# Three bf16 parts of a fetched row, added in PSUM instead of on VectorE

## The diff under test

The three matmuls of the parts, of `width` columns each, add up in the same PSUM columns in place of one matmul of three times the width; ScalarE copies the sum once for all 4 rows, straight into the gathered rows. The SBUF buffer `fetched` and the two additions of VectorE are gone. ScalarE now waits for `rows_free` (the gathered buffer is released) before it copies, and VectorE waits for the copy only before the first row that comes from it.

```diff
-        fetched_ps = [[bank[b + j] for j in range(kp)] for b, kp in zip((4, 0), KP)]
+        fetched_ps = [psum[:, b * 512:(b + kp) * 512].rearrange("p (j w) -> p j w", j=kp) for b, kp in zip((4, 0), KP)]
...
                                 for j in range(KP[s]):
-                                    last = nc.tensor.matmul(fetched_ps[s][j][:, 0:PARTS * width],
-                                                            node_hot[g][:, b, j * P:(j + 1) * P],
-                                                            parts[:, t, :, 0:width],
-                                                            start=t == 0, stop=t == TILES - 1)
+                                    for c in range(PARTS):
+                                        last = nc.tensor.matmul(fetched_ps[s][:, j, 0:width],
+                                                                node_hot[g][:, b, j * P:(j + 1) * P],
+                                                                parts[:, t, c, 0:width], start=t == 0 and c == 0,
+                                                                stop=t == TILES - 1 and c == PARTS - 1)
...
                     act.wait_ge(node_hot_used, n * HOT_GROUPS + 2 * HOT_GROUPS)
-                    act.wait_ge(fetched_summed, n + 1)
-                    for j in range(KP[s]):
-                        last = nc.scalar.activation(fetched[:, j, 0:PARTS * width], fetched_ps[s][j][:, 0:PARTS * width],
-                                                    ACT.Copy)
-                    last.then_inc(fetched_copied, 1)
                     if ahead:
                         load_ids(order, i + 1, s)
+                    act.wait_ge(rows_free, n + 1)
+                    nc.scalar.activation(gathered[s][:, KG[s]:K, 0:width], fetched_ps[s][:, :, 0:width], ACT.Copy)\
+                        .then_inc(fetched_copied, 1)
...
-                    dve.wait_ge(fetched_copied, n + 1 + RING)
-                    rows = gathered[s][:, KG[s]:K, 0:width]
-                    part = lambda c: fetched[:, 0:KP[s], c * width:(c + 1) * width]
-                    step(v.tensor_tensor(rows, part(0), part(1), ALU.add))
-                    step(v.tensor_tensor(rows, rows, part(2), ALU.add))
-                    dve.sem_inc(fetched_summed, 1)
                     wait_rows(0)
...
                     if message:
                         wait_rows(1)
+                        dve.wait_ge(fetched_copied, n + 1 + RING)
                         message(m, s, fill)
...
                         if k == GATHERS[s][1][0] and not message:
                             wait_rows(1)
+                        if k == KG[s] and not message:
+                            dve.wait_ge(fetched_copied, n + 1 + RING)
```

More of the change, by code:

```diff
@@ L189, in build @@
         parts = take([TILES, PARTS, WIDE], BF16)
-        fetched = take([max(KP), PARTS * WIDE])
         take = carver(region[:])
@@ L455, in build @@
         fetched_copied = sem("fetched_copied")
-        fetched_summed = sem("fetched_summed")
         elu_input = sem("elu_input")
@@ L1544, in scan_edges @@
                 with dve.Fori(0, LOOPS - 1) as i:
-                    step.enter(i, RING * (K + 3 + (8 if message else 0)))
+                    step.enter(i, RING * (K + 1 + (8 if message else 0)))
                     for s in range(RING):
@@ L1660, in _ @@
             with dve.Fori(0, ROUNDS - 1) as r:
-                step.enter(r, 1 + CHUNKS * (K + 3) + 2 + 5 * NTG)
+                step.enter(r, 1 + CHUNKS * (K + 1) + 2 + 5 * NTG)
                 scan_edges(r + P_MAX, 1, ALU.max, limit)
```

## The program it belongs to

```python
def _max_agg_conv(x, src, dst, W, b, n_nodes):
    h = jnp.einsum('nd,od->no', x, W) + b
    m = jax.ops.segment_max(h[src], dst, num_segments=n_nodes)
    return jnp.where(jnp.isneginf(m), 0.0, m)
...
    msg = attention[:, :, None] * Wh[dst]
    h_prime = jnp.zeros_like(Wh).at[src].add(msg)
```

## Baseline

| | |
|---|---|
| time, median of 3 runs | 7080.9 us (7080.41 to 7087.52) |
| time of the profiled execution | 7083.32 us |
| its span in the profile | 7081.5 us |
| granted clock of TensorE, mean | 0.92 |
| busy: TensorE matmuls, VectorE, GpSimd | 5857.1, 5481.0, 4720.9 us |
| busy: ScalarE, weight loads | 1242.6, 3594.0 us |
| the one-hot matmuls of the passes (L817) | 4559.2 us, 27600 matmuls of 327 ns |
| the two additions of the parts (L1505, L1506) | 191.0 and 192.9 us, 276 of each |
| the copies from PSUM (L1066) | 454.3 us, 1104 of them |

### Its profile

How to read it: one execution, slowest core, us unless ns; L and a number is a source line. 1 busy time by engine, 2 the same in 40 slices (tenths; PEclk the granted TensorE clock), 3 DMA queues, 4 the chain that set the end, 5 groups by cost and what they waited for, 6 DMA issues and landing times.

```text
span 7081.5 us, 128398 instructions
## 1 busy us (share of the span) xinstructions
PE 5857.1 (83%) x37821; PEld 3594.0 (51%) x37822; DVE 5481.0 (77%) x16478; ACT 1242.6 (18%) x2469; POOL 4720.9 (67%) x4568
## 2 busy tenths in 40 slices
PE   2784558669999399996999969997899969999498
PEld 2663224435555255553555535554555545555376
DVE  9888998889999788775887768776787767777534
ACT  0442444201111011111111111111111110101022
POOL 0887777167777567776777767776677767777500
PEclk9876789879999699997999979998899979999799
DMA  1221225323333233332333323333334333333332
GB/s 53 81 81 60 86 95 180 103 73 110 116 110 117 71 116 129 121 126 87 128 128 124 123 93 129 125 123 115 99 129 128 121 107 112 121 126 121 130 121 84
DMA packets 276619, 779.06 MB, mean 110 GB/s; under 512 B 107978, under 2 KB 156904, under 8 KB 231048
## 3 DMA queue, kind: packets, MB, share of 16 engines
q1 hardware_dynamic: 90824, 491.76, 18.1%
q0 software_dynamic: 145920, 249.73, 14.0%
q10 hardware_dynamic: 39744, 36.19, 2.0%
HBM read 409.09 MB, written 368.25 MB: 110 GB/s over the span
## 4 chain that ended last, share of the span: by engine, by line
POOL 28%; PE 27%; DVE 19%; issue 18%; DMA 6%; DVEq 2%; ACT 0%; POOLq 0%; SPq 0%
POOL edge_rows L649 26%; PE psum L817 17%; DMA edge_rows<-table,src_i 4%; PE psum L875 4%; DVE edge_rows L1531 4%; DVE hot_area L1481 3%; DVE hot_area L1425 2%; PE psum L866 2%; PE psum L881 2%; DVE hot_area L1428 2%; POOL R L649 2%; DVE region L1232 1%; DVE region L1161 1%; DVE edge_rows L1161 1%; DVEq L1420 1%
## 5 line engine op out<-in xcount | busy, mean ns | idle before, releaser
L817 PE MATMUL psum<-region,hot_area 128*128 128x384 bf16 (+1 forms) x27600 | 4559.2, 327 | 181.6 <-DVE hot_area L1481 125.7
L817 PEld LDWEIGHTS psum<-region,hot_area 128*128 128x128 bf16 x27600 | 2675.6, 97 | 2064.4 <-DVE hot_area L1481 183.6
L649 POOL DMA_INDIRECT edge_rows<-table,src_i x2990 | 2977.2, 996 | 1036.4 <-issue 907.1
L1481 DVE TENSOR_SCALAR hot_area<-ids_row,node_id 128x512 bf16<-128x512 int16 x6900 | 2335.1, 362 | 205.3 <-PE psum L817 197.5
L1531 DVE SCALAR_TENSOR_TENSOR edge_rows<-edge_rows,key 128x128 f32<-128x128 f32 x3680 | 1261.5, 343 | 538.7 <-DMA edge_rows<-table,src_i 533.0
L653 POOL DMA_INDIRECT payload_sorted<-sorted_sb,dst_i x782 | 868.3, 1110 | 403.8 <-issue 237.8
L1066 ACT ACTIVATE region<-psum 128x384 f32<-128x384 f32 (+1 forms) x1104 | 454.3, 499 | 2033.9 <-PE psum L817 2032.2
L649 POOL DMA_INDIRECT edge_rows<-wide_table,dst_i x598 | 688.1, 1151 | 182.2 <-issue 182.2
L855 PE MATMUL psum<-hot_area 128*128 128x400 bf16 x992 | 245.0, 403 | 229.3 <-DVE hot_area L1428 226.4
L1066 ACT ACT_TABLE_LOAD x110 | 141.1, 1283 | 1509.6 <-PE psum L817 1508.6
L1440 DVE TENSOR_TENSOR region<-region,psum 128x512 f32<-128x512 f32 (+1 forms) x336 | 205.7, 628 | 235.8 <-PE psum L875 233.7
(11 more groups left out here) (288 smaller groups left out, 3606.1 us busy)
## 6 DMA issues: line engine op xcount, KB each, us to landing
running_d<-edge_rows SPq DMA_DIRECT2D x230, 1088.0 KB
hot_area<-pair_counts SPq DMA_DIRECT2D x34, 1600.0 KB
running_s<-edge_rows SPq DMA_DIRECT2D x46, 1088.0 KB
edge_rows<-table,src_i POOLq DMA_INDIRECT x2990
ids_row<-fetched_ids_d ACTq DMA_DIRECT2D x230, 128.0 KB, 3.0
R<-pair_counts SPq DMA_DIRECT2D x16, 1600.0 KB, 6.7
H<-hi_rows SPq DMA_DIRECT2D x47, 544.0 KB
pair_counts<-R SPq DMA_DIRECT2D x13, 1600.0 KB
```

The lines of the kernel that those rows point to most:

```text
L649: pool.indirect_dma_start(out=out_, out_offset=None, in_=table_, in_offset=bass.IndirectOffsetOnAxis(ap=index, axis=0)).then_inc(done, 16)
L817: last = nc.tensor.matmul(fetched_ps[s][j][:, 0:PARTS * width], node_hot[g][:, b, j * P:(j + 1) * P], parts[:, t, :, 0:width], start=t == ...
L1481: made = v.tensor_scalar(node_hot[g][:, b, 0:KP[s] * P], ids_row[s][:], node_id[:, t:t + 1], None, ALU.is_equal)
```

## On the chip

Faster: a run takes 1.1% less time than it did.

| | before | after |
|---|---|---|
| time, median of 4 runs | 7084.21 us | 7011.66 us (7007.73 to 7017.05) |
| ratio, 95% interval | | 0.9894 [0.9879, 0.9909] |
| profiled execution, its span | 7083.32, 7081.5 us | 7007.73, 7005.9 us |

The kernel is 1.1% faster. From the page of the changed kernel: busy time of each engine, the chain that ended last, and the costliest groups (busy us, mean ns of one, idle time before and its releaser).

What follows compares the result with a forecast made beforehand. TensorE was taken to bound the first half of max passes, GpSimd the second half and attention. Gains of 70 us in five max passes and 32 us in attention, together 100 us, gave 6980 us, range 6920 to 7100.

Steps and rivals of the forecast that it cites:

- the weight loads of narrow matmuls hide: TensorE, all passes: 128-column matmuls take 55 ns each, loads included; loads not hiding, about 10,400 or 9000 us, chance 0.12.
- three narrow matmuls in place of a wide one cost TensorE 0.2 us a chunk: TensorE, each chunk: three matmuls make 165 ns where one took 163, so a chunk costs 16.5 us, up 0.2.
- TensorE sets the first half of a max pass and GpSimd the second, and the five passes gain 70 us: Max passes: only the GpSimd-paced half gains, about 0.3 us a chunk on average, 14 us a pass, 70 for five.
- the attention pass gains 32 us: Attention pass, paced by GpSimd: 18.9 us a chunk becomes 18.2, 46 chunks times 0.7 us, 32 us.
- the additions hold up the gathers that overlap them: GpSimd gathers under VectorE's additions take 1.74 us against 0.94; removing the additions saves 0.5 to 0.8 us a chunk.

## Review

### Why the prediction was right, and where it was not

The forecast was 6980 us, faster by 100 us, with 6920 to 7100; measured were 7011.66 us, faster by 72.5 us. The main cause: in the kernel before, the length of the attention pass and of the max passes is that of GpSimd's gathers, and the additions on VectorE lengthen them. In the attention pass the gain of 48 us is their removal, for with two such additions put back 46.6 us of it were gone. In the max passes only 28.7 us came of it, because the narrow matmuls raise TensorE's time to 16.75 us a chunk, and that is the new floor: with one wide matmul in their place the same kernel took 99 us less in the five passes. That the total fell well inside the range is partly luck, since the max passes gained 41 us less than forecast and the attention pass 16 us more.

**That the weight loads of narrow matmuls hide: right.** A matmul of 128 columns with its own load took 55.8 ns, 300 in 16.75 us chunk after chunk, at a granted clock of 1.00. The Trainium skill, "TensorE: Matmul & The Clock Gate", section "Back-to-back issue gap", gives about 81 ns for a sustained stream; the trace does not agree. The formula that it gives for the gap of an isolated matmul at full clock, columns / 2.4 + 2.5 ns, comes to 55.8 ns for 128 columns and 162.5 for 384; the 55.8 and 162.5 measured in a long stream agree with it.

**That three narrow matmuls in place of a wide one cost TensorE 0.2 us a chunk: mis-sized.** The step took 163 ns for the old matmul from a stretch and 55 ns for the new from a burst of four, rounded. Measured from chunk to chunk, 16.25 us became 16.75 us, 0.5 us more, or 2.5 ns for each of the 200 added matmuls. TensorE then held every max pass from end to end, and no shorter gather could pay off there: 13 gathers of 0.968 us with their gaps are 16.5 us. The size of it was shown by undoing the split alone (one wide matmul, only the first part copied): 6912.4 us, ratio 0.9747, with 99 us off the five max passes. So the additions, copies and waits that the change removes are worth about 179 us by that ratio, and the three narrow matmuls give 104 back.

**That TensorE sets the first half of a max pass and GpSimd the second, and the five passes gain 70 us: wrong for the first half, and too much.** They gained 28.7 us. (By the step's own terms, 0.2 us lost in one half and 0.7 gained in the other, the mean is 0.25 us a chunk and five passes give 58 us, not 70.) In the first part TensorE never paused, but it did not set the length: GpSimd needed 16.6 us for the 13 gathers of a chunk there, against TensorE's 16.25, waited for hardly anything, and ended the second pass 17.5 us after TensorE. So what counts is GpSimd's time before against TensorE's after: 16.6 us became 16.75 in the first part, a small loss, and 17.2 became 16.75 in the last part, a gain of 0.4. The first four passes gained 1.7 to 5.1 us each. The fifth gained 14.1; its gathers had been slower than those of the others (1008 ns against 993 in the second), for a reason that no run shows. Nor did the max passes need the additions gone: with two of them put back into the changed kernel the five passes took 4243.6 us against 4243.9, and with nothing but the matmuls split in the kernel before, additions and four copies kept, 4250.6 us. There the additions cost nothing once TensorE needs 16.75 us; what the removal of additions, copies and waits could have given shows only with the wide matmul, 4144.7 us.

**That the attention pass gains 32 us: too little, and mostly not for the reason given.** It gained 48 us, all of it in shorter gathers (1151 to 1069 ns, 598 of them, while GpSimd never waited), and with two such additions put back, 46.6 us of that were gone. The prediction had the additions hold up the gathers that overlap them. By the timelines that is 11.6 us in a stretch of 760. The larger part is that the pass's own multiply of 2.41 us, which the change does not touch, lengthens gathers by 56 us in that stretch where it did by 84, as it starts at another moment of the gather. That the moment is what makes the difference is read from the timelines; no run moved the multiply alone. Putting compares of the same length where the additions were, which hardly hold up a gather themselves, brought back 22 us of gathers in the profiled execution but only 11 us by the ratios, whose intervals overlap, so a share of VectorE's time, through the moment at which the multiply starts, is likely and not shown. With the multiply replaced by compares in both kernels, 30 of the 48 us stayed, now since VectorE itself held the old kernel at 18.3 us a chunk and TensorE the new one at 17.6.

The Trainium skill, "SBUF — State Buffer", section "Who interferes with whom", says that a VectorE instruction with two SBUF inputs contends with a GpSimd instruction that reads SBUF. The traces agree: a gather under the multiply took 3.43 us where a free one takes 0.94, and it made no difference that additions or multiply were written as scalar_tensor_tensor, still with two SBUF inputs (ratios 1.0009 and 1.0003). Length counts as well: VectorE's scans of 0.34 us also have two SBUF inputs, and in 710 us of a max pass of the changed kernel the 427 gathers that overlap them took 0.94 to 1.10 us.

What stays open: why the multiply falls 0.13 to 0.15 us into a gather in 37 of 43 chunks with the change, and before it mostly 0.19 to 0.20 us into one (21 of 40) or just ahead of one (10 of 40). The waits suggest that VectorE then starts from the landing of the last gather (it waited for it 40 times in 760 us, 14 times before) instead of from its own backlog; no run isolates it.

### What to carry to other kernels

Where two engines are within 5% of each other, price both for the unit of work that repeats, from one of its events to the same one of the next, before adding up gains: the gain ends at the second engine, and 2.5 ns for each extra matmul, 200 times a chunk, move that floor. An engine that never pauses need not be the one that sets the length: see which one ends the pass last, and whether the other waits. Where GpSimd issues the gathers, look under which VectorE instructions they grow, all of them and not only those that the change removes; one long instruction with two SBUF inputs can cost more than the two that the change takes away (83.8 against 11.6 us in 760 us here).

### What the runs showed of the hardware

- Splitting the matmuls alone made the kernel before faster, ratio 0.9963 [0.9949, 0.9977], although TensorE needed 0.5 us more a chunk: gathers of the last part of a max pass took 982 ns instead of 1016.
- A 2.41 us instruction of VectorE holds up a gather that started 0.19 or 0.20 us before it by 2.49 us, and not one that started 0.13 to 0.15 us before it (1.02 to 1.04 us), whose successor then takes 2.03. A gather that starts 0.12 to 0.27 us after such an instruction takes 2.95 to 3.11 us.
- Compares of 128x512 int16 against one word of a partition, four in a row where the additions had been, hardly lengthen a gather: the 82 that overlapped them in 760 us of the attention pass, clear of the multiply, took 0.94 to 1.08 us.
- A matmul of 128 columns with its own 128x128 weight load takes 55.8 ns in an unbroken stream at a granted clock of 1.00, one of 384 columns 162.5 ns.
